# Sampled-softmax loss on one core: accumulating masks, x in groups of four, a later pair of dots, and the id row issued by ScalarE

### Which function is being tuned?

```python
# 2048 samples, 1024 sampled ids, vocabulary 125000, width 64, all float32
inputs = front_emb[movie_id[:, 0]]
true_w, true_b = after_emb[labels], after_bias[labels]
samp_w, samp_b = after_emb[sampled_ids], after_bias[sampled_ids]
true_logits = jnp.sum(inputs * true_w, axis=-1) + true_b - jnp.log(expected_count(labels))
sampled_logits = inputs @ samp_w.T + samp_b - jnp.log(expected_count(sampled_ids))[None, :]
hits = sampled_ids[None, :] == labels[:, None]
sampled_logits = jnp.where(hits, sampled_logits - 1e9, sampled_logits)
logits = jnp.concatenate([true_logits[:, None], sampled_logits], axis=1)
loss = logsumexp(logits, axis=1) - logits[:, 0]
# expected_count(i) = -expm1(1024 * log1p(-(log(i + 2) - log(i + 1)) / log(125001)))
```

### What does the change do?

Negated logits in PSUM are scaled by 2^-30, through x and the bias, so that a mask of 0 or 1 stands for a hit, and the scale is taken back in the minimum. DVE makes its masks from a float copy of the id row, in the form of the instruction that also writes an accumulator (`hits`, which nothing reads); the copy is one more instruction of ACT. The id row is issued by ACT ahead of its table load and no longer by SyncE. Tiles 8 to 15 of x are turned and written by fours. DVE's masks stand at other places between the tiles, one of them ahead of the low part of w and one in place of three around the first x; the first eight tiles' dots are one batch, and the batch of tiles 8 to 11 comes behind the last minimum.

```diff
+SHRINK = 2.0 ** -30
...
-X_GROUPS = [(0, 1), (1, 2)] + [(t, t + 2) for t in range(2, TILES, 2)]
+X_GROUPS = [(0, 1), (1, 2), (2, 4), (4, 6), (6, 8), (8, 12), (12, 16)]
 ACT_MASKS = (0, 1, 2, 5, 8, 10, 12, 14)
 
 BATCHED = 12
-T_GROUPS = [(0, 4), (4, 8), (8, 12), (12, 13), (13, 14), (14, 15), (15, 16)]
+T_GROUPS = [(0, 8), (8, 12), (12, 13), (13, 14), (14, 15), (15, 16)]
+BATCHES = 2
...
-            sp.dma_start(sample_ids[:, :], sample_row.rearrange("(a n) -> a n", a=1).to_broadcast([P, SAMPLES])
-                         ).then_inc(row_in, 16)
...
             turn_x(0)
             turn_b(3)
             turn_x(1)
+
+            turned_behind = {1: 2, 2: 3, 4: 4, 6: 5, 9: 6}
             for t in range(TILES):
-                if t % 2 == 0 and 2 <= t < TILES - 2:
-                    turn_x(group_of(t + 2))
                 pe.wait_ge(xT_ok, group_of(t) + 1)
                 score(t)
-                if t == 0:
-                    turn_x(group_of(2))
+                if t in turned_behind:
+                    turn_x(turned_behind[t])
...
         def _(act):
+            act.dma_start(sample_ids[:, :], sample_row.rearrange("(a n) -> a n", a=1).to_broadcast([P, SAMPLES])
+                          ).then_inc(row_in, 16)
             nc.scalar.preload_act_table_set("natural_log_exp_and_others")
...
-                nc.scalar.activation(masks[:, t, :], masks[:, t, :], ACT.Exp, bias=ln_big[:, 0:1],
-                                     scale=-256.0).then_inc(act_mask, 1)
+                nc.scalar.activation(masks[:, t, :], masks[:, t, :], ACT.Exp, scale=-256.0).then_inc(act_mask, 1)
...
-                nc.scalar.mul(xT[0:EMBED, x_cols(g)], psum[0:EMBED, x_bank(g), 0:n], -1.0).then_inc(x_high_ok, 1)
+                nc.scalar.mul(xT[0:EMBED, x_cols(g)], psum[0:EMBED, x_bank(g), 0:n], -SHRINK).then_inc(x_high_ok, 1)
...
+            nc.scalar.copy(sample_f[:, :], sample_ids[:, :]).then_inc(sample_f_ok, 1)
...
+            raised_behind = {1: 3, 3: 4, 6: 5, 9: 6}
             for t in range(TILES):
                 exps(t)
-                if t % 2 == 0 and t + 4 < TILES:
-                    raise_x(group_of(t + 4))
+                if t in raised_behind:
+                    raise_x(raised_behind[t])
...
             def make_mask(t):
-                V.tensor_scalar(masks[:, t, :], sample_ids[:, :], label[:, t:t + 1], -NEG_INF, ALU.is_equal,
-                                ALU.mult).then_inc(dve_mask, 1)
+                V.tensor_scalar(masks[:, t, :], sample_f[:, :], label[:, t:t + 1], None, ALU.is_equal, ALU.add,
+                                accum_out=hits[:, t:t + 1]).then_inc(dve_mask, 1)
...
+            dve.wait_ge(sample_f_ok, 1)
+            make_mask(DVE_MASKS[0])
             lower_w(0)
             lower_w(1)
             dve.wait_ge(log_count_ok, 1)
             split_b(0, 3)
             lower_w(2)
-            dve.wait_ge(row_in, 16)
-            make_mask(DVE_MASKS[0])
-            make_mask(DVE_MASKS[1])
             split_b(3, 4)
             lower_w(3)
             lower_x(0)
-            make_mask(DVE_MASKS[2])
+            make_mask(DVE_MASKS[1])
             lower_x(1)
-            make_mask(DVE_MASKS[3])
...
-                                       scale=1.0, scalar=3e38, op0=ALU.add, op1=ALU.min,
+                                       scale=1.0 / SHRINK, scalar=3e38, op0=ALU.add, op1=ALU.min,
...
-            masks_made = 4
             dve.wait_ge(pool_consts_ok, 1)
+            lowered_behind = {1: 2, 2: 3, 4: 4, 7: 5, 10: 6}
+            masked_behind = {1: DVE_MASKS[2], 3: DVE_MASKS[3], 5: DVE_MASKS[4], 6: DVE_MASKS[5], 8: DVE_MASKS[6],
+                             11: DVE_MASKS[7]}
+            dotted_behind = {11: 0, 15: 1}
             for t in range(TILES):
                 mask_and_reduce(t)
-                if t == 0:
-                    lower_x(group_of(2))
-                if t % 2 and t + 3 < TILES:
-                    lower_x(group_of(t + 3))
-                if masks_made < len(DVE_MASKS) and t % 2:
-                    make_mask(DVE_MASKS[masks_made])
-                    masks_made += 1
-                if t in (10, 12, 14):
-                    dot((t - 10) // 2)
+                if t in lowered_behind:
+                    lower_x(lowered_behind[t])
+                if t in masked_behind:
+                    make_mask(masked_behind[t])
+                if t in dotted_behind:
+                    dot(dotted_behind[t])
```

More of the change, by code:

```diff
@@ L17 @@
 TILES = BATCH // P
-NEG_INF = -1e9
 BANK = 512
@@ L76, in log_uniform_loss @@
         ident = sb("ident", [P, P])
-        ln_big = sb("ln_big", [P, 1])
+        sample_f = sb("sample_f", [P, SAMPLES])
         w_rows = sb("w_rows", [P, SAMPLE_TILES, TWICE + 1])
@@ L119, in log_uniform_loss @@
         sums = sb("sums", [P, TILES])
+        hits = sb("hits", [P, TILES])
         log_sums = sb("log_sums", [P, TILES])
@@ L148, in group_of @@
         def group_of(t):
-            return t if t < 2 else t // 2 + 1
+            return t if t < 2 else t // 2 + 1 if t < 8 else t // 4 + 3
         def w_cols(q):
@@ L182, in log_uniform_loss @@
         logits_ok = sem("logits_ok")
+        sample_f_ok = sem("sample_f_ok")
         act_square = sem("act_square")
@@ L345, in _ @@
             act.wait_ge(b_turned, 2)
-            nc.scalar.copy(b_parts[0:2, 0:BANK], psum[0:2, 4, :]).then_inc(b_low_ok, 1)
+            nc.scalar.mul(b_parts[0:2, 0:BANK], psum[0:2, 4, :], SHRINK).then_inc(b_low_ok, 1)
             square(5)
@@ L350, in _ @@
             act.wait_ge(b_turned, QUARTERS)
-            nc.scalar.copy(b_parts[0:2, BANK:], psum[0:2, 5, :]).then_inc(b_high_ok, 1)
+            nc.scalar.mul(b_parts[0:2, BANK:], psum[0:2, 5, :], SHRINK).then_inc(b_high_ok, 1)
             raise_x(1)
@@ L403, in lower_x @@
                 n = x_cols(g).stop - x_cols(g).start
-                V.scalar_tensor_tensor(xT[EMBED:, x_cols(g)], psum[0:EMBED, x_bank(g), 0:n], -1.0,
+                V.scalar_tensor_tensor(xT[EMBED:, x_cols(g)], psum[0:EMBED, x_bank(g), 0:n], -SHRINK,
                                        xT[0:EMBED, x_cols(g)].bitcast(f32), ALU.mult, ALU.subtract).then_inc(xT_ok, 1)
@@ L408, in _ @@
             V.memset(ones[:, :].bitcast(f32), 1.0).then_inc(dve_consts_ok, 1)
-            V.memset(ln_big[:, :], math.log(-NEG_INF))
             dve.wait_ge(limits_ok, 1)
@@ L529, in _ @@
             link(V.tensor_tensor(base[:, :], base[:, :], log_count[:, SAMPLE_TILES:], ALU.add))
-            dve.wait_ge(dot_ok, BATCHED // 4)
+            dve.wait_ge(dot_ok, BATCHES)
             V.tensor_tensor(gap[:, 0:BATCHED], base[:, 0:BATCHED], dots[:, 0:BATCHED], ALU.subtract).then_inc(gap_ok, 1)
-            for k in range(BATCHED // 4, len(T_GROUPS)):
+            for k in range(BATCHES, len(T_GROUPS)):
                 dot(k)
```

### Where does the old version spend its time?

One profiled execution on the slowest core, in us unless ns is written; L12 is line 12 of the kernel. 1 busy time (PEld: TensorE's weight loads), 2 busy tenths in 40 slices (PEclk: granted clock), 3 DMA queues, 4 the chain that ended last, 5 costly groups with the idle time before them and its releaser, 6 DMA issues.

```text
span 59.1 us, 603 instructions
## 1 busy us (share of the span) xinstructions
PE 33.7 (57%) x137; PEld 22.4 (38%) x137; DVE 44.7 (76%) x129; ACT 42.1 (71%) x69; POOL 40.2 (68%) x48
## 2 busy tenths in 40 slices
PE   0000094989439386997995879696988693000000
PEld 0000044535215255783773566355754570000000
DVE  3799888859697838994997997985999993671630
ACT  5302999479958093999979979999999959127020
POOL 5076777768777777767777776777776777776000
PEclk9999999999999999999999999999999999999555
DMA  0853122212000021000111001111101111111000
GB/s 0 161 153 100 45 56 70 53 45 50 22 22 22 22 42 25 22 22 22 35 25 29 22 22 39 23 23 37 31 23 23 23 25 42 23 23 23 23 0 6
DMA packets 1715, 2.17 MB, mean 37 GB/s; under 512 B 944, under 2 KB 944, under 8 KB 1712
## 3 DMA queue, kind: packets, MB, share of 16 engines
q0 software_dynamic: 1280, 1.59, 11.8%
q1 hardware_dynamic: 432, 0.55, 4.2%
HBM read 2.13 MB, written 0.01 MB: 36 GB/s over the span
## 4 chain that ended last, share of the span: by engine, by line
POOL 63%; issue 21%; DMA 7%; POOLq 2%; DVE 2%; ACT 1%; DVEq 0%
POOL x_rows L221 27%; POOL t_rows L221 23%; POOL w_rows L221 13%; DMA t_rows<-after,rows 4%; DMA id_cols<-ids 3%; POOLq L57 2%; DVE prod L504 0%; ACT rest L371 0%; ACT ratio L369 0%; DVE rows L414 0%; DVE neg_gap L536 0%; DVE wrap L412 0%; DVE loss L539 0%; DVE wrapped L413 0%; DVEq L502 0%
## 5 line engine op out<-in xcount | busy, mean ns | idle before, releaser
L494 DVE CUSTOM_DVE_ANT_0 psum<-psum,masks 128x1024 f32<-128x1024 f32 x16 | 19.5, 1232 | 0.8 <-PE psum L279 0.6
L327 ACT ACTIVATE psum<-psum,lowest 128x1024 f32<-128x1024 f32 x16 | 17.2, 1077 | 3.9 <-DVE lowest L494 3.8
L221 POOL DMA_INDIRECT x_rows<-front,rows x16 | 16.1, 1005 | 4.9 <-issue 4.9
L221 POOL DMA_INDIRECT t_rows<-after,rows x16 | 15.5, 969 | 4.9 <-issue 4.9
L277 PE MATMUL psum<-wT_high,xT 128*128 128x512 f32 x32 | 13.7, 429 | 3.7 <-ACT psum L327 3.7
L279 PE MATMUL psum<-b_parts,ones 128*128 128x512 f32 x32 | 12.7, 397 | 0.0
L278 PE MATMUL psum<-wT_low,xT 128*128 128x512 f32 x32 | 12.6, 395 | 0.0
L308 ACT ACTIVATE masks<-sample_ids,neg_label 128x1024 f32<-128x1024 int32 x8 | 9.2, 1145 | 3.5 <-DMA sample_ids<-sample_row 3.5
L221 POOL DMA_INDIRECT w_rows<-after_twice,rows x8 | 7.7, 967 | 3.8 <-issue 2.1
L313 ACT ACTIVATE masks<-masks,ln_big 128x1024 f32<-128x1024 f32 x8 | 9.2, 1150 | 0.0
L277 PEld LDWEIGHTS psum<-wT_high,xT 128*128 128x128 f32 x32 | 6.0, 188 | 7.3 <-issue 6.5
(11 more groups left out here) (79 smaller groups left out, 30.7 us busy)
## 6 DMA issues: line engine op xcount, KB each, us to landing
sample_ids<-sample_row SPq DMA_DIRECT2D x1, 512.0 KB, 4.3
x_rows<-front,rows POOLq DMA_INDIRECT x16, 2.4
t_rows<-after,rows POOLq DMA_INDIRECT x16, 2.4
w_rows<-after_twice,rows POOLq DMA_INDIRECT x8, 2.5
id_cols<-ids SPq DMA_DIRECT2D x1, 20.0 KB, 1.6
out<-loss SPq DMA_DIRECT2D x1, 8.0 KB, 1.4
```

Of the source, the lines that this page charges most:

```text
L221: return pool.indirect_dma_start(dst, None, table, bass.IndirectOffsetOnAxis(ap=rows[:, col:col + 1], axis=0))
L327: nc.scalar.activation(logits(t), logits(t), ACT.Exp, bias=lowest[:, t:t + 1], scale=-1.0, accum_out=sums[:, t:t + 1]).then_inc(exp_ok, 1)
L494: V.tensor_tensor_reduce(out=logits(t), in0=logits(t), in1=masks[:, t, :], scale=1.0, scalar=3e38, op0=ALU.add, op1=ALU.min, accum_out=low ...
```

### How long did it take before?

| what | us |
|---|---|
| median of three runs | 60.98 (60.80 to 61.04) |
| the profiled execution | 60.88, its span in the trace 59.1 |
| busy of the span: PE, DVE, ACT, POOL | 33.7, 44.7, 42.1, 40.2 |
| SyncE issues the load of the ids | at 0.74, landed at 2.36 |
| SyncE issues the row of sample ids (512 KB) | at 1.17, landed 4.3 later |
| ACT's load of its function table | 0.73 to 2.01 |
| POOL's first gather, its last one | begins at 3.27, ends at 53.22 |
| first minimum in DVE, last one | begins at 19.37, at 51.53 |
| last exponential in ACT | begins at 52.84 |
| last single dot in DVE | begins at 56.05 |

### Faster or slower?

Slower: a run takes 4.5% more time than it did.

The changed kernel takes 64.07 us (median of ten runs, 63.14 to 64.58) against 60.95 us before (ten runs, 60.62 to 61.21): a ratio of 1.0448, with a 95% interval of 1.0398 to 1.0497. It is slower by 4.5%. The profiled execution took 64.29 us, its span in the trace 62.5 us against 59.1.

What follows compares the result with a forecast made beforehand. The prediction took the kernel as bound by POOL's 40 gathers, one after the other. From 60.98 us it took 1.2 for gathers no longer held up and added 0.1 for the id row: 59.9 us, range 59.2 to 60.9.

Steps and rivals of the forecast that it cites:

- POOL gains 1.2 us: On POOL's chain of gathers: accumulating masks no longer hold up the seven gathers beside masks, minus 1.2 us.
- The form's price: In DVE's masks: the accumulating form takes some 1.25 us against 752 ns, so DVE pays eight times 0.5 us.
- DVE's longer masks stay off the chain: In DVE between tiles: fewer x instructions, earlier tile 1 and moved dots pay for the masks; last minimum near 50 to 51.
- Tile 1 no longer waits for the turn of tiles 2 and 3: At tile 1: no longer behind that turn, helping pay for DVE's longer masks; no size of its own given.
- The batch of dots behind the last minimum frees it: At DVE's last minimum: before, it started at 51.53, held by a batch waiting for its rows; moving the batch helps pay.
- The id row, earlier by 0.4 us, costs 0.1 us: On the chain's front: the row starts some 0.4 us earlier, beside the ids' 1.62 us; 0.1 us allowed.
- A DVE that becomes the limit would end near 60.9: In DVE: longer masks make it the limit, ending near 60.9 us; chance of slower overall 0.12.
- the strongest way to be slower: At the ids' load: the 512 KB row gets ahead, POOL's chain starts 1.5 us later, 61.3 us; slower overall 0.12.

### Why was the prediction wrong?

The prediction was 59.9 us and faster; measured were 64.07 us against 60.95, outside its range and on the other side.

**The main cause.** The change writes the low part of x for tiles 8 to 11 right behind the minimum of tile 7, and the next minimum is tile 8's, which needs the products made from it. DVE waits 2.17 us there for TensorE, and 0.5 us more ahead of tile 10's minimum, behind a stretch in which TensorE ran at half its clock. With the high and the low parts of x for tiles 8 to 15 written one tile earlier, and nothing else changed, the kernel takes 61.20 us: 2.9 us of the 3.1 by medians, 2.5 by ratios.

Point by point, as the prediction put it:

- *POOL gains 1.2 us, since masks in the accumulating form don't hold its gathers up.* Right. From the first to the last gather it gained 1.38 us, of which about 1.2 are the seven gathers beside masks and 0.2 one that had begun within a product of the dots; with the masks alone the kernel before fell to 59.72 us, by 1.3 us. The form's price was right too: 1.28 us for a mask, forecast 1.25. (The gather of 0.95 us that the prediction compares is the next one, begun at 38.34, and not the next but one; nothing hangs on it.)
- *DVE's longer masks stay off the chain, since fewer x instructions, an earlier tile 1 and the moved dots pay for them; the last minimum comes near 50 to 51.* This step failed. It came at 55.49. The sum was one of busy time, and it left out how far ahead of its minimum each low part is written. Before, from tile 4 on, two other minima stood between the write and the minimum that needs it; in the change, for tiles 8 to 11, none. With the fours of x written one tile earlier the last minimum came at 52.74, with the id row back on SyncE as well at 51.73. The masks alone were no obstacle: with them and everything else as before the last minimum came at 50.66.
- *Tile 1 no longer waits for the turn of tiles 2 and 3.* Right and small: from the first minimum to the second it is 1.53 us, where it was 2.67, but the third comes only 0.3 us sooner behind the first than before, as it waits for those tiles' low part.
- *The batch of dots behind the last minimum frees it.* In part. Its wait of 1.5 us for label rows is gone, but the last minimum then waits 0.7 us for TensorE's logits, whose slot comes late.
- *The id row, earlier by 0.4 us, costs 0.1 us.* Mis-sized. With the row issued by ScalarE the ids landed 2.87 us after their issue and not 1.62; in time, issuing the row from SyncE behind the ids again gave 0.8 us by ratios (1.4 by medians), and the row alone on the kernel before cost 0.7 us. The prediction had this as the strongest way to be slower, at 1.5 us on POOL's chain; it is real, and about half of that in time.
- *A DVE that becomes the limit would end near 60.9.* Mis-sized, and for another reason than the one given: DVE's chain did become the limit, at 64.07, by its waits for TensorE; with the longer masks alone the kernel took 59.72.

With the row issued by SyncE again and the fours of x written one tile earlier the kernel takes 60.53 us, faster than before by 0.9%. Against the kernel before with the new masks alone 0.8 us are still missing. Up to the minimum of tile 11 the two traces are level (43.71 and 43.64); behind it the first has a mask and the batch of eight dots in one block of 2.5 us without a minimum, which leaves ACT waiting for 1.6 us. That this is the 0.8 us was not tested.

### What carries over to other kernels?

When producers and consumers share an in-order engine, add up more than busy time: for each piece written for another engine, count what stands between the write and the instruction that needs the answer. The groups of four saved 0.3 us of DVE's busy time (seven writes of x for 3.2 us, not nine for 3.5) and lost 2.5 to 2.9 us because a write stood directly ahead of its use; one tile earlier repaired it. A wait that is hidden behind another chain shows up as soon as that chain gets shorter or its own gets longer, so ask of each part of a change which chain it is read on. And a small load that everything waits for should be issued ahead of a large one and not at the same moment, even if the large one is issued from another engine: with 0.4 us between the two issues the ids landed 1.0 to 1.3 us sooner here.

### What did the runs show of the hardware?

- A small load issued at the same moment as a large one landed late, although another engine issued the large one. With the 512 KB row issued by ACT at 0.74, at the same moment as the 20 KB of ids by SyncE, the ids landed after 2.87 us, and after 2.82 to 2.90 in all three profiles with that order; with the row issued by SyncE behind them, after 1.62 to 1.86 us in five. The Trainium skill, page "DMA: Bandwidth & Descriptors", section "Queues, rings and completion order", says that a DMA engine takes the queues in turn, one packet of each. These landing times agree with it, though no run here shows the order of single packets.
- The form in which DVE makes a mask decided whether GpSimd's gathers suffered. Beside masks of 752 ns gathers took up to 1.21 us in the kernel before, and up to 1.45 with its x by fours; beside masks in the accumulating form, of 1276 ns, 0.94 to 0.95. (The masks' input changed from int32 to float32 with the form; no run separates the two.) The Trainium skill, page "SBUF — State Buffer", section "Who interferes with whom", says the same: tensor_scalar can run in a mode that takes the ports shared with GpSimd, but not in the form that writes out its accumulator. The trace agrees as far as it goes.
- A product of two operands in SBUF holds a gather up as well. With the row on SyncE and the fours of x earlier the product of the eight dots ran from 46.06 to 46.76, and the gather begun at 46.15 took 1.42 us in place of 0.94; with the fours of x earlier alone, product from 47.06, gather begun at 47.17, 1.40 us. Where the gather began first, as at 49.66 in the changed kernel with the product at 49.82, it took 0.94. (The reduction that follows each product was not taken apart from it.) The same section of that page infers that such a product, taking only the read side, leaves the making of descriptors alone. For these gathers the traces don't agree with it, and the measurement decides. (A gather's row also shows `rows` as an input, the row numbers in SBUF; whether reading them or the making of descriptors was held up, no run here tells.)
- After 3.2 us in which TensorE did nothing the granted clock went to 0.50 for 3.2 us, with the products already running again; after a pause of 0.87 us at the same place, with the fours of x earlier, it stayed at 1.00. With only the id row put back on SyncE the pause was 3.19 us, and the granted clock from 36.60 to 40.00 was 0.55. So the wait on TensorE's input was paid for twice here.
